# The expert loop: next turn's first up product moved ahead of the second down product, and the gather turned round

**Trace summary.** One profiled execution on the slowest core, in us unless ns is written; L12 is line 12 of the kernel. 1 busy time (PEld: TensorE's weight loads), 2 busy tenths in 40 slices (PEclk: granted clock), 3 DMA queues, 4 the chain that ended last, 5 costly groups with the idle time before them and its releaser, 6 DMA issues.

```text
span 1238.8 us, 19079 instructions
## 1 busy us (share of the span) xinstructions
PE 1154.4 (93%) x7356; PEld 807.4 (65%) x7357; DVE 648.5 (52%) x1150; ACT 535.2 (43%) x895; POOL 46.8 (4%) x14
## 2 busy tenths in 40 slices
PE   4999899999989999999999999995899999999998
PEld 4876687866769887978797889784443333334333
DVE  4307961059748878887888788877311111111111
ACT  4213672225858754864586458652111121111121
POOL 2210002200040000000000000000000000000000
PEclk9999999999999999999999999998699999999999
DMA  7000020000046235624652454347105409939995
GB/s 311 6 1 1 2 104 34 1 1 2 35 171 247 81 141 206 227 102 136 212 202 102 163 220 168 122 148 302 71 0 235 171 0 408 404 153 424 422 423 221
DMA packets 28664, 197.51 MB, mean 159 GB/s; under 512 B 3664, under 2 KB 4176, under 8 KB 4944
## 3 DMA queue, kind: packets, MB, share of 16 engines
q1 hardware_dynamic: 28624, 196.95, 41.0%
HBM read 196.42 MB, written 0.52 MB: 159 GB/s over the span
## 4 chain that ended last, share of the span: by engine, by line
PE 80%; DVE 10%; ACT 5%; issue 4%; DVEq 0%; DMA 0%; ACTq 0%
PE bank L1607 15%; PE bank L79 13%; PE bank L81 13%; PE bank L80 13%; PE bank L1626 8%; PE bank L583 5%; PE bank L608 3%; ACT w_hi L88 3%; PE bank L1575 2%; PE bank L1154 2%; DVE w_lo L97 2%; PE bank L631 2%; DVE s_own L514 2%; DVE raw L514 1%; PE bank L1179 1%
## 5 line engine op out<-in xcount | busy, mean ns | idle before, releaser
L97 DVE TENSOR_TENSOR w_lo<-raw,w_hi 128x2048 fp32r<-128x2048 f32 x74 | 170.6, 2306 | 32.7 <-ACT w_hi L88 32.5
L88 ACT ACTIVATE w_hi<-raw 128x2048 fp32r<-128x2048 f32 x78 | 148.9, 1919 | 41.1 <-PE bank L81 40.7
L1607 PE MATMUL bank<-piece,xg 128*64 128x512 f32 x520 | 142.4, 599 | 0.0
L79 PE MATMUL bank<-hT_hi,w_hi 128*128 128x256 f32 x384 | 109.3, 285 | 5.5 <-DVE hT_lo L937 5.5
L81 PE MATMUL bank<-hT_hi,w_lo 128*128 128x256 f32 x384 | 108.6, 283 | 0.0
L80 PE MATMUL bank<-hT_lo,w_hi 128*128 128x256 f32 x384 | 108.6, 283 | 0.0
L1626 PE MATMUL bank<-piece,hidden_T 128*64 128x512 f32 x416 | 95.0, 597 | 10.1 <-ACT hidden_T L1424 10.1
L1607 PE MATMUL bank<-raw,xg 128*64 128x512 f32 x312 | 97.5, 614 | 0.7 <-ACT xg L1412 0.7
L540 DVE COPY v_all<-bank 128x512 f32<-128x512 f32 x32 | 22.1, 692 | 126.3 <-PE bank L81 126.3
L1536 DVE TENSOR_TENSOR hidden<-bank,silu 128x512 f32<-128x512 f32 x26 | 18.0, 692 | 121.7 <-PE bank L1607 121.7
L1545 DVE TENSOR_TENSOR y_lo<-bank,y_hi 128x512 fp32r<-128x512 f32 x13 | 9.0, 692 | 136.0 <-ACT y_hi L1435 136.0
(11 more groups left out here) (238 smaller groups left out, 2381.5 us busy)
## 6 DMA issues: line engine op xcount, KB each, us to landing
raw<-w_stream SPq DMA_DIRECT2D x96, 1024.0 KB, 4.8
piece<-w_stream SPq DMA_DIRECT2D x72, 1024.0 KB, 10.1
raw<-ctx_t SPq DMA_DIRECT2D x8, 1024.0 KB, 7.0
rows<-layer_rows SPq DMA_DIRECT2D x4, 1280.0 KB, 6.6
raw<-w_cross SPq DMA_DIRECT2D x4, 1024.0 KB, 6.2
v_all<-mask SPq DMA_DIRECT2D x1, 1024.0 KB, 6.9
x_res<-x SPq DMA_DIRECT2D x1, 512.0 KB, 3.5
out<-x_res SPq DMA_DIRECT2D x1, 512.0 KB, 2.8
```

Source lines behind the costliest of these rows:

```text
L79: pe.matmul(out, w_hi, m_hi, start=first, stop=False)
L88: act.activation(dst[:].rearrange("p k n -> p (k n)"), m.raw[:, s % RING, :], ACT.Copy).then_inc(m.hi_done[s % RING], 1)
L97: eng.tensor_tensor(l_[:].rearrange("p k n -> p (k n)"), m.raw[:, s % RING, :], h[:].rearrange("p k n -> p (k n)").bitcast(F32), ALU.subtr ...
L1607: last = pe.matmul(m.bank[group][strip(s), :], m.xg[:, k, :], m.piece[2 * group + s][:, k, :], start=k == 0, stop=k == KT - 1, tile_positi ...
```

**Timings so far.**

| what | value |
|---|---|
| median time | 1240.96 us |
| the profiled execution: time, span | 1240.64 us, 1238.8 us |
| TensorE busy | 1154.4 us (93%) |
| mean granted TensorE clock | 0.985 |
| up products, L1607: span of one (16 records), in the loop | 3.43 or 3.58 us |
| down products, L1626: span of one | 3.58 or 3.65 us |
| waits of TensorE for hidden_T from 905 us to the end | 10.1 us, 13 times, 0.8 us at most |
| turns (y_hi copies, L1435) | 13 |
| first DMA issue of each expert's weights after the first | 940.98, 1021.38, 1048.17, 1101.77, 1128.58, 1155.37, 1182.17 us |
| mean rate of the DMA from 1110 to 1200 us | 421 to 422 GB/s, share 1.01 |

**Reference program.**

```python
weights, selected_experts = jax.lax.top_k(gate_logits, TOPK)      # TOPK = 2
weights = jax.nn.softmax(weights)
...
layer_1 = _gmm(sorted_hidden, w0, onehot)        # 512 -> 2048
layer_2 = _gmm(sorted_hidden, w1, onehot)        # 512 -> 2048
intermediate = jax.nn.silu(layer_1) * layer_2
layer_3 = _gmm(intermediate, wo, onehot)         # 2048 -> 512
...
combined = unsort * jnp.ravel(weights)[:, None]
out = jnp.sum(combined.reshape(-1, TOPK, D), axis=1)
```

**Patch.** The first up product of a turn is done in the turn before, between the second turning and the second down product, and for the first turn ahead of the loop. The gather uses the selection as the stationary operand and the token rows as the moving one, in two strips of 256 features; its result has tokens in rows, is copied out, transposed on TensorE in two blocks, and copied again. The gather stands ahead of the last up product, its transposes behind it. VectorE adds up the scattered rows after it has built the next selection. A second entry of the expert table is read per turn.

```diff
-    m.xg = m.sb("xg", [P, KT, SLOTS])
+    m.xg_tok = m.sb("xg_tok", [P, XG_COLS])
+    m.xg = m.sb("xg", [P, XG_COLS])
...
     def gathered(i):
         act.wait_ge(m.gather_mm, i + 1)
-        act.activation(m.xg[:].rearrange("p k t -> p (k t)"), m.bank[XG_BANK][:, 0:KT * SLOTS], ACT.Copy).then_inc(
-            m.xg_done, 1)
+        act.activation(m.xg_tok[:], m.bank[XG_BANK][:, 0:XG_COLS], ACT.Copy).then_inc(m.xg_tok_done, 1)
+        act.wait_ge(m.xgT_mm, i + 1)
+        act.activation(m.xg[:], m.bank[XG_BANK][:, XG_COLS:2 * XG_COLS], ACT.Copy).then_inc(m.xg_done, 1)
...
-        add_up(i)
         hidden(0)
         dve.wait_ge(m.pickT_mm, i + 1)
         build(lambda b: m.slot_of[:, b, bass.ds(i + 1, 1)])
+        add_up(i)
         hidden(1)
...
     def gather(i):
         pe.wait_ge(m.pick_done, i + 1)
-        for k in range(KT):
-            for b in range(B):
-                last = pe.matmul(m.bank[XG_BANK][:, k * SLOTS:(k + 1) * SLOTS], m.xn_tok[:, b, k * P:(k + 1) * P],
-                                 m.pick[:, b, 0:SLOTS], start=b == 0, stop=b == B - 1)
+        for b in range(B):
+            for s in range(2):
+                last = pe.matmul(m.bank[XG_BANK][strip(s), 0:XG_COLS], m.pick[:, b, 0:SLOTS],
+                                 m.xn_tok[:, b, s * XG_COLS:(s + 1) * XG_COLS], start=b == 0, stop=b == B - 1,
+                                 tile_position=(0, s * SLOTS))
         last.then_inc(m.gather_mm, 1)
+
+    def gathered_by_feature(i):
+        pe.wait_ge(m.xg_tok_done, i + 1)
+        for t in range(XG_COLS // P):
+            last = pe.transpose(m.bank[XG_BANK][:, XG_COLS + t * P:XG_COLS + (t + 1) * P],
+                                m.xg_tok[:, t * P:(t + 1) * P], m.ident[:])
+        last.then_inc(m.xgT_mm, 1)
...
     gather(0)
+    gathered_by_feature(0)
+    pe.wait_ge(m.xg_done, 1)
+    up(0, 0)
     n = turns(pe, m)
     pe.wait_ge(m.table_ready, 1)
     with pe.Fori(0, n) as i:
         expert = pe.value_load(m.expert_of[0:1, bass.ds(i, 1)], min_val=0, max_val=E - 1)
+        after = pe.value_load(m.expert_of[0:1, bass.ds(i + 1, 1)], min_val=0, max_val=E - 1)
...
-        pe.wait_ge(m.xg_done, i + 1)
-        up(0)
+        up(1, expert)
         scatter(i)
-        up(1)
         for b in range(B):
             last = pe.transpose(m.bank[TURN_BANK][:, b * P:(b + 1) * P], m.pick[:, b, :], m.ident[:])
         last.then_inc(m.pickT_mm, 1)
-        up(2)
+        up(2, expert)
         turned(0)
-        up(3)
         pe.wait_ge(m.acc_done, i * B + B)
         gather(i + 1)
+        up(3, expert)
+        gathered_by_feature(i + 1)
         down(0)
         turned(1)
+        pe.wait_ge(m.xg_done, i + 2)
+        up(0, after)
         down(1)
     scatter(n)
```

More of the change, by code:

```diff
@@ L1293 @@
 XG_BANK, TURN_BANK, Y_BANK, OUT_BANKS = 6, 4, 5, (6, 7)
+XG_COLS = D // 2
 BELOW_ALL = -3e38
@@ L1359, in moe_memory @@
      m.pickT_mm, m.pickT_done, m.up_mm, m.silu_done, m.hidden_done, m.hiddenT_mm, m.hidden_T_done,
-     m.down_mm, m.y_hi_done, m.y_lo_done, m.scatter_mm, m.acc_done, m.table_ready) = m.sems(
+     m.down_mm, m.y_hi_done, m.y_lo_done, m.scatter_mm, m.acc_done, m.table_ready, m.xgT_mm, m.xg_tok_done) = m.sems(
         "xn2_ready xn2_mm xn2_T logit_mm gap_done gap_exp_done routed_done rank_mm n_ready "
         "pick_done gather_mm xg_done pickT_mm pickT_done up_mm silu_done hidden_done "
-        "hiddenT_mm hidden_T_done down_mm y_hi_done y_lo_done scatter_mm acc_done table_ready")
+        "hiddenT_mm hidden_T_done down_mm y_hi_done y_lo_done scatter_mm acc_done table_ready xgT_mm xg_tok_done")
 def turns(eng, m):
@@ L1572, in gather, with xg_rows @@
         pe.wait_ge(m.pick_done, i + 1)
-        for k in range(KT):
-            for b in range(B):
-                last = pe.matmul(m.bank[XG_BANK][:, k * SLOTS:(k + 1) * SLOTS], m.xn_tok[:, b, k * P:(k + 1) * P],
-                                 m.pick[:, b, 0:SLOTS], start=b == 0, stop=b == B - 1)
-        last.then_inc(m.gather_mm, 1)
+        for b in range(B):
[3 more added lines that the diff above has]
+                                 tile_position=(0, s * SLOTS))
+        last.then_inc(m.gather_mm, 1)
+    def gathered_by_feature(i):
[4 more added lines that the diff above has]
+        last.then_inc(m.xgT_mm, 1)
+    def xg_rows(k):
+        per_strip = XG_COLS // P
+        return m.xg[:, (k % per_strip) * P + (k // per_strip) * SLOTS:(k % per_strip) * P + (k // per_strip + 1) * SLOTS]
     def scatter(before):
@@ L1590, in strip, with loaded, up @@
         return slice(s * SLOTS, (s + 1) * SLOTS)
+    def loaded(k, expert):
+        before = S_MOE // RING if k < RING else 0
+        pe.wait_ge(m.piece_loaded[k], (expert + before + 1) * 16)
+    def up(group, expert):
+        for s in range(2):
+            loaded(2 * group + s, expert)
+        for k in range(KT):
+            for s in range(2):
+                last = pe.matmul(m.bank[group][strip(s), :], xg_rows(k), m.piece[2 * group + s][:, k, :],
+                                 start=k == 0, stop=k == KT - 1, tile_position=(0, s * SLOTS))
+        last.then_inc(m.up_mm, 1)
     gather(0)
+    gathered_by_feature(0)
+    pe.wait_ge(m.xg_done, 1)
+    up(0, 0)
     n = turns(pe, m)
@@ L1621, in down @@
             for s in range(2):
-                loaded(2 * UP_GROUPS + 2 * h + s)
+                loaded(2 * UP_GROUPS + 2 * h + s, expert)
             pe.wait_ge(m.hidden_T_done, i * HALVES + h + 1)
```

**Estimate beforehand.** TensorE was taken to bound the expert loop, 26.80 us a turn. From 1241.0 us, minus 18.5 (1.42 us a turn, 13 turns), plus 3.5 (spare product) and 2 (weight wait), came 1228 us, range 1223.5 to 1234.0.

**After the run.** The edit saved 0.99% of the run time.

| | before | after |
|---|---|---|
| median time | 1242.08 us (1240.55 to 1243.49, 4 runs) | 1228.84 us (1227.99 to 1233.4, 4 runs) |
| ratio, 95% interval | | 0.9901 (0.9872 to 0.993) |
| profiled execution: time, span | 1240.64 us, 1238.8 us | 1233.4 us, 1231.4 us |
| mean granted TensorE clock in it | 0.985 | 0.977 |
| one turn, without waits for weights | 26.80 us | 24.96 us |

The change saves about 13 us. The profiled execution after is the slowest of its four; its loop starts 4.45 us later than before, behind stages whose work the change does not touch. The granted clock was 0.98 there from 500 to 600 and from 600 to 700 us, where it was 1.00 before, which makes an estimated 4 us.

What follows compares the result with a forecast made beforehand.

Steps and rivals of the forecast that it cites:

- The hole of 0.76 us a turn behind the second turning: Expert loop, before the second down product: TensorE waits for ScalarE's hidden_T copy; the next first up product saves 0.76 us.
- The gather, 1.93 to an estimated 0.9 us plus 0.37 us of transposes: Each turn's gather: 8 records of 256 columns replace 16 records; with two added transposes, copies hidden, it saves 0.66 us.
- A saving of 1.42 us a turn: Expert loop: the filled hole (0.76 us) and cheaper gather (0.66 us) together, 18.5 us over 13 turns.
- The spare up product of the last turn, 3.5 us: Last turn of the expert loop: a next up product is done for nothing, giving back 3.5 us.
- The waits for weights, an estimated 2 us: Last turn's first up product: waits an estimated 2 us, as weight loads fall further behind a turn of 25.4 us.
- the weights of four experts loaded in a row would come slower than a turn uses them: Weight queue from 1101.77 us: four experts loaded at 30.3 us each, more than a turn of 25.4 us.
- the queue would idle at the head of the row: Start of the four-expert load row: up(1) frees its buffers two products after up(0), idling the queue an estimated 3 us.
- The way to a slower kernel: Loop's top: late queue start and two table reads cost over 1 us a turn; about 1243 us; slower chance 0.04.

**Why the prediction was right, and where it missed.**

The prediction was 1228.0 us, 13 us less than before; the kernel took 1228.84 us. The total held, but two of its terms were too small, and they lie on opposite sides: the turn saved 5.5 us more than forecast, and the waits for weights cost 8.2 us more. That the total came within 1 us is in part luck.

**The main cause of the measured time.** A turn is one pass of the expert loop, over 64 token slots. But for waits TensorE is busy without a break in it, so a turn is the sum of TensorE's pieces and waits, and the change made that sum 1.84 us smaller, 26.80 to 24.96 us, some 24 us over 13 turns. About half of this was taken back by weights that came too late (10.2 us) and by a spare product (3.6 us). The first gather of all, ahead of the loop and at half clock, gave another 1.7 us (2.00 instead of 3.69). From that gather on, the traces make it 11.9 us in all. Shown by runs: the gather turned round alone took 1234.5 us and the new order alone 1235.0 us, where the kernel before took 1243.5; and with the loads of the later experts cut to three quarters the changed kernel took 1222.6 us, its waits for weights gone, while the same cut left a turn of the kernel before at 26.80 us (1240.8 us in all).

**The hole of 0.76 us a turn behind the second turning, in which TensorE waited for ScalarE's copy of the hidden rows.** Right: the next first up product fills it, and the 10.1 us of waits for hidden_T are gone.

**The gather, 1.93 to an estimated 0.9 us plus 0.37 us of transposes.** Right in mechanism; it measured 1.01 and 0.37 us. The copies to and from the transposes stayed hidden.

**A saving of 1.42 us a turn: too small, it was 1.84.** The step priced each product at what it took before. But a product takes 3.43 us behind work in two strips of the array and 3.58 us behind work over its full width, such as transposes, and the new order groups like with like. The trace before had all the numbers (3.43 behind the down product, 3.58 behind full-width work, 3.65 behind the hole), and the prediction took them as one range, 3.43 to 3.65. The six products made 21.40 us a turn before and make 21.03 now; the transposes of the selection went from 0.37 to 0.22 us; against these 0.52 us stand 0.11 us by which the new gather was taken too short. Missed: 0.42 us a turn, 5.5 us in all.

**The spare up product of the last turn, 3.5 us.** Right: it ran, 3.58 us. It was not taken out by itself in any run.

**The waits for weights, an estimated 2 us: far too small, they cost 10.2 us.** One wait was forecast, in the last turn; there were two, of 2.4 and 4.8 us, in the products done ahead for the last two turns. That the weights of four experts loaded in a row would come slower than a turn uses them, and that the queue would idle at the head of the row, was right: the row lasted 125.5 instead of 121.1 us, 4.4 more, where 3 were expected. Three things had been left out. With a shorter turn than forecast the first up product of the last turn comes an estimated 4 x 0.42 = 1.7 us earlier. The loads of one piece pair end later than the mean rate says: by that rate the last expert's first pair, with ten pieces of 2.49 us between it and the end of the row at 1212.0 us, would have been in at an estimated 1187.1 us, and TensorE was released at 1189.74. And TensorE's clock: after the 4.8 us wait the up product ran at 0.50 of the clock and took 6.51 instead of 3.58 us. The Trainium skill warns of the same in "TensorE: Matmul & The Clock Gate", section "Loop structure matters more than you think": matmuls behind a long wait for DMA run cold. This trace agrees for the wait of 4.8 us and not for that of 2.4 us, behind which the product took 3.65 us; that the two belong together is shown by the run with shortened loads, where the slow product went with the wait: from the first gather on it took 10.3 us less, and not 7.2.

**Why both parts together save less than their sum.** Alone, the gather saves 10.4 us and meets no wait for weights at a turn of 26.10 us; alone, the order saves 10.2 us and waits once, 2.4 us, at 25.65 us a turn. Together, at 24.96 us, the loop waits twice and loses 10.2 us, so of 20.6 us only 11.9 are left (7.7 us of the difference are waits and what follows them; the rest is in the first turn, where the clock returns at another moment in each run). The turn itself did add up: 0.70 and 1.15 us shorter alone, 1.84 together. An expert's twelve pieces take 29.9 us at the 421 GB/s of the trace, more than a turn of either kernel: in a row of four experts the loads fall behind turn by turn, and at 24.96 us a turn they fall so far behind that TensorE waits. How much of the wait is the queue's idling at the head of the row, and how much the mere length of the loads, was not separated by a run; the trace gives 4.4 us to the row's longer stretch.

**The way to a slower kernel**, table reads at the loop's top costing over 1 us a turn, did not come: the second up product follows the second down product in 3.43 us, without a break.

**What to carry to other kernels.**

Where an engine has no idle time, add up one period row by row, and give each row the duration that its neighbour sets: here the same product took 3.43 or 3.58 us by what stood ahead of it. Then look at the next resource with the new period: where the loads of a turn already take longer than the turn, a shorter turn runs into them sooner and the gains of several parts no longer add up, and here 20.6 us of gain in two parts became 11.9 us. And a wait can cost more than its length: behind 4.8 us of waiting the next product took 2.9 us more, at half clock.

**What the runs showed of the hardware.**

- A change between two strips of 64 columns and the full width of the array cost TensorE 0.15 us each time (3.58 against 3.43 us for the same product; 0.37 against 0.22 us for the same two transposes).
- A wait of 2.4 us left the granted clock at 1.00 and the product behind it at 3.65 us; one of 4.8 us was followed by a clock of 0.50 (1.2 GHz) for 5 us and a product of 6.51 us, where it takes 3.58 us.
- The gather took 1.93 us as 16 records with a 128-wide stationary and 64 moving columns, and 1.01 us as 8 records of 256 moving columns in two strips side by side; two transposes of its result took 0.37 us more.
- Loads that ran at 419 to 426 GB/s did not slow TensorE: with a quarter of them taken away a turn of the kernel before stayed at 26.80 us, and the ratio of the times was 0.9991 (0.9981 to 1.0001).
